# Linear attention with keys times queries first, in place of a context state

### What is the reference?

```python
def layer0(Q, KV):                      # weights and biases left out of the list
    q = heads(layer_norm(Q) @ Wq + bq); k = heads(KV @ Wk + bk); v = heads(KV @ Wv + bv)
    x = Q + (join(softmax(q @ k.T / 4) @ v) @ Wo + bo)
    return x + silu(layer_norm(x) @ W1 + b1) @ W2 + b2

def layer1(query, ctx):
    Q_phi, K_phi = elu(query), elu(ctx)
    KV = einsum('bnd,bne->bde', K_phi, ctx)
    Z = 1.0 / (einsum('bnd,bd->bn', Q_phi, K_phi.sum(axis=1)) + 1e-6)
    x = query + einsum('bnd,bde->bne', Q_phi, KV) * Z[..., None]
    return layer_norm(x) * gamma + beta
```

### What was edited?

The product of transposed keys and queries, 120x256 for a batch, is formed first (`mixing`) in the free half of the bank of X that takes the transposed queries. Its high and low parts are then multiplied by the context rows. The context state, its product and its split go. The keys are kept with features on the partitions and computed from the transposed context; raw contexts and keys lie in rings of four. The period's order on TensorE, ScalarE and VectorE is changed around this: `linear_attention` comes after the transposes of the keys, half of the third feed-forward step stands where the state was computed, and VectorE does the first hidden block ahead of the residual. In the first periods, loads are issued in another order, the spreading of the biases moves from VectorE to ScalarE, and the splits of W1 and W2 come later. On the DMA-issuing engine the copies of the keys are issued ahead of the next batch's loads. In the last two batches' periods the order follows the same scheme, in halves for the last batch.

```diff
             def load_c(b):
-                for sem_ in (cT_ps, k_phi_set, c_split):
-                    wait(sp, sem_, number(b) - 1)
-                sp.dma_start(cs[:, b.slot], ctx[bass.ds(number(b), 1)].rearrange("b k d -> k (b d)")
-                             ).then_inc(c_loaded[b.slot], 16)
+                for sem_ in (cT_ps, c_split):
+                    wait(sp, sem_, number(b) - 3)
+                sp.dma_start(cs[:, ring(b)], ctx[bass.ds(number(b), 1)].rearrange("b k d -> k (b d)")
+                             ).then_inc(c_loaded[ring(b)], 16)
+            sp.dma_start(bq_row, bq.rearrange("(a d) -> a d", a=1)).then_inc(bq_loaded, 16)
             load_weight(wqkvo_in[:, 1], Wk, wkv_loaded)
             load_weight(wqkvo_in[:, 2], Wv, wkv_loaded)
-            sp.dma_start(bq_row, bq.rearrange("(a d) -> a d", a=1)).then_inc(bq_loaded, 16)
-            load_x(Batch(0, 1))
-            load_c(Batch(0, 1))
-            load_weight(wqkvo_in[:, 3], Wo, wo_w1_loaded)
-            load_weight(w1_in, W1, wo_w1_loaded)
             for i, v in ((2, bv), (5, ln_ff_g), (6, ln_ff_b)):
                 load_columns(i, v, dense_small_loaded)
             sp.dma_start(b1_row, b1.rearrange("(a d) -> a d", a=1)).then_inc(b1_loaded, 16)
             sp.dma_start(bo_row, bo.rearrange("(a d) -> a d", a=1)).then_inc(dense_small_loaded, 16)
+            load_weight(wqkvo_in[:, 3], Wo, wo_w1_loaded)
+            load_weight(w1_in, W1, wo_w1_loaded)
+            load_x(Batch(0, 1))
+            load_c(Batch(0, 1))
             load_weight(w2_in, W2, w2_loaded)
             for dst, v in ((b2_all, b2), (gamma_all, gamma), (beta_all, beta)):
...
                 new = g is not None and not (isinstance(g.half, int) and g.half == 0)
+                if f is not None:
+                    copy_keys()
...
@@ -305,10 +312,8 @@
                 if new:
                     load_c(g)
                     load_x(g)
-                if f is not None:
-                    copy_keys()
-                    if not is_first(f):
-                        copy_queries()
+                if f is not None and not is_first(f):
+                    copy_queries()
...
+            def mixing(e):
+
+                pe.wait_ge(qpT_split, done(e))
+                pe.wait_ge(kp_split, done(e))
+                split_mm(X[0:LK, 1, LQ:2 * LQ], lambda c, s: (kp_hi, kp_lo)[s][:, c],
+                         lambda c, m: (qpT_hi, qpT_lo)[m][:, c], KD).then_inc(mix_ps, 1)
...
             def linear_attention(e, b, tiles=range(QT)):
-                pe.wait_ge(qpT_split, done(e) + (tiles[0] if is_last(e) else 0))
-                pe.wait_ge(kv_split, done(e, KD))
+                pe.wait_ge(mix_split, done(e) + (tiles[0] if is_last(e) else 0))
+                pe.wait_ge(c_split, done(e))
                 if b is not None:
...
                 for t in tiles:
-                    split_mm(S[:, 2 + t, 0:KVW], lambda c, s: (qpT_hi, qpT_lo)[s][:, c, t * P:(t + 1) * P],
-                             lambda c, m: (kv_hi, kv_lo)[m][:, e.slot, c], KD).then_inc(la_ps, 1)
+                    split_mm(S[:, 2 + t, 0:KVW], lambda _, s: (mix_hi, mix_lo)[s][:, t * P:(t + 1) * P],
+                             lambda _, m: (c_hi, c_lo)[m][:, e.slot], 1).then_inc(la_ps, 1)
...
             def k_columns(f, a, e):
                 pe.wait_ge(k_copied, done(f))
                 if e is not None:
-                    pe.wait_ge(qpT_split, done(e))
+                    pe.wait_ge(mix_split, done(e))
...
+            def x_columns(f, e):
                 pe.wait_ge(xn_set, done(f))
                 if not is_first(f):
                     pe.wait_ge(k_split, done(f))
+                if e is not None:
+                    pe.wait_ge(mix_split, done(e))
                 rows_to_columns(X[:, 1], xn).then_inc(xT_ps, 1)
...
-            def linear_state(b, d, f):
-                pe.wait_ge(kp_split, done(b))
-                pe.wait_ge(c_split, done(b))
-                if d is not None:
-                    pe.wait_ge(act_set, done(d, NU))
-                elif f is not None:
-                    pe.wait_ge(v_copied, done(f))
-                for c in range(KD):
-                    split_mm(X[:, 2 + c, 0:KVW], lambda _, s: (kp_hi, kp_lo)[s][:, c * P:(c + 1) * P],
-                             lambda _, m: (c_hi, c_lo)[m][:, b.slot], 1).then_inc(kv_ps, 1)
...
                 if p == 0:
                     pe.wait_ge(max_stacked, 16 * 2 * done(a))
                     pe.wait_ge(maxT_split, done(a))
-                    if b is not None:
-                        pe.wait_ge(hT_split, done(b))
+                if p == 1 and b is not None:
+                    pe.wait_ge(hT_split, done(b))
...
-            def attend(a, b, f, G):
+            def attend(a, d, f, G):
                 pe.wait_ge(probs_set, done(a, PAIRS, 2 * G + 2))
                 if G == 0:
                     pe.wait_ge(v_copied, done(a))
-                    if b is not None:
-                        pe.wait_ge(kv_split, done(b, KD))
+                    if d is not None:
+                        pe.wait_ge(act_set, done(d, NU))
...
                 if f is not None:
                     context_columns(f, a, d, e)
...
                 elif f is not None:
                     if e is not None:
                         q_phi_columns(e, a)
                     up(0, [0])
                     project_kv(f, a, b)
                     if e is not None:
+                        mixing(e)
+                    up(0, [1])
+                    up(1, [0])
+                    k_columns(f, a, e)
+                    if e is not None:
                         linear_attention(e, b)
-                    up(0, [1])
-                    k_columns(f, a, e)
-                    up(1, [0])
                 if a is not None:
                     if is_first(a):
                         pe.wait_ge(w1_set, 1)
                     scores(a, b, e, 0, 0)
+                up(1, [1])
+                if f is None and e is not None:
+                    linear_attention(e, b)
+                if a is not None:
                     scores(a, b, e, 0, 1)
-                up(1, [1])
                 if b is not None:
...
                     hidden_columns(b, a)
                 if f is not None:
                     down(1)
-                if b is not None:
-                    linear_state(b, d, f)
+                down(2, [0])
                 if a is not None:
                     for p in range(4):
                         scores_T(a, b, p)
-                down(2)
+                down(2, [1])
                 if a is not None:
...
+            def spread_dense():
+                act.wait_ge(dense_small_loaded, DENSE_SMALL_COUNT)
+                act.wait_ge(ones_set, 1)
+                for k in range(KD):
+                    nc.scalar.activation(bv_wide[:, k], ones[:, 0:P], ACT.Identity, scale=cols[:, 2, k:k + 1])
+                act.wait_ge(ff_tilt_set, 2)
+                for k in range(KD):
+                    last = nc.scalar.activation(ff_tilt_wide[:, k], ones[:, 0:P], ACT.Identity, scale=tilt[:, 1, k:k + 1])
+                last.then_inc(dense_spread, 1)
...
+                def keys_exp():
+
+                    act.wait_ge(cT_split, done(f))
+                    wait(act, kp_split, number(f) - 3)
+                    nc.scalar.activation(k_phi[:, ring(f)], X[:, 0, 0:KD * LK].rearrange("p (k q) -> p k q", k=KD),
+                                         ACT.Relu, scale=-1.0).then_inc(c_mined, 1)
+                    act.wait_ge(c_mined, done(f))
+                    nc.scalar.activation(k_phi[:, ring(f)], k_phi[:, ring(f)], ACT.Exp, scale=-1.0).then_inc(c_exped, 1)
+
+                def mixed_high():
+                    act.wait_ge(mix_ps, done(e))
+                    wait(act, la_ps, QT * number(e))
+                    nc.scalar.copy(mix_hi[:], X[0:LK, 1, LQ:2 * LQ]).then_inc(mix_hid, 1)
+
...
                 if e is not None:
                     act.wait_ge(qpT_ps, done(e))
-                    wait(act, la_ps, QT * number(e))
+                    wait(act, mix_ps, number(e))
                     columns_hi(qpT_hi, 1).then_inc(qpT_hid, 1)
+                if f is not None and not is_first(f):
+                    keys_exp()
...
+                        spread_dense()
                     act.wait_ge(kv_rows_ps, done(f))
                     wait(act, k_ps, number(f))
                     nc.scalar.copy(k_rows[:], X[0:LK, 3, 0:D]).then_inc(k_copied, 1)
@@ -755,6 +806,12 @@
                             v_aug[:, f.slot].rearrange("k (i u c) w -> k i c u w", i=2, u=2)[:, i, :, :, 0:DH],
                             X[0:LK, 3, D + i * P:D + (i + 1) * P].rearrange("k (c u e) -> k c u e", c=4, u=2))
                     last.then_inc(v_copied, 1)
+                    if is_first(f):
+                        keys_exp()
+                if is_last(d):
+                    gate(2)
+                if e is not None:
```

(144 more changed lines are left out.)

19 lines of the change are left out of this document (9 added, 10 removed).

### Where does the old version spend its time?

One profiled execution on the slowest core, in us unless ns is written; L12 is line 12 of the kernel. 1 busy time (PEld: TensorE's weight loads), 2 busy tenths in 40 slices (PEclk: granted clock), 3 DMA queues, 4 the chain that ended last, 5 costly groups with the idle time before them and its releaser, 6 DMA issues.

```text
span 888.4 us, 21171 instructions
## 1 busy us (share of the span) xinstructions
PE 846.9 (95%) x7230; PEld 771.3 (87%) x7230; DVE 714.1 (80%) x1640; ACT 551.2 (62%) x1228; POOL 607.8 (68%) x949
## 2 busy tenths in 40 slices
PE   5859999999999999999999999999999999998985
PEld 3548999999999999999999999999999999998885
DVE  4667888888888888888888888888888888887765
ACT  3526666676666666666666676666667666665541
POOL 9234477677677776776777667776776776776765
PEclk9879999999999999999999999999999999999998
DMA  7333344332334433233444322334433133443001
GB/s 215 58 54 65 73 84 85 67 72 60 62 76 85 84 72 78 65 64 60 84 85 84 72 70 61 62 74 84 84 73 79 54 75 59 83 84 68 10 6 36
DMA packets 57680, 63.64 MB, mean 72 GB/s; under 512 B 8035, under 2 KB 45029, under 8 KB 57574
## 3 DMA queue, kind: packets, MB, share of 16 engines
q1 hardware_dynamic: 56870, 61.51, 33.2%
q10 hardware_dynamic: 704, 0.79, 0.7%
HBM read 15.87 MB, written 8.39 MB: 27 GB/s over the span
## 4 chain that ended last, share of the span: by engine, by line
PE 90%; DVE 4%; issue 2%; ACT 2%; POOL 1%; DMA 1%; SPq 0%; POOLq 0%; DVEq 0%; ACTq 0%
PE X L529 19%; PE X L439 19%; PE X L327 17%; PE S L545 7%; PE X L561 6%; PE S L455 6%; PE S L327 5%; PE X L369 4%; PE S L369 2%; PE X L385 1%; PE X L467 1%; POOL a_lo L1270 0%; PE S L352 0%; DMA cnT<-in_L_xattn_bq_dram 0%; POOL x_bo L1299 0%
## 5 line engine op out<-in xcount | busy, mean ns | idle before, releaser
L1270 POOL TENSOR_TENSOR a_lo<-act_f,a_hi 128x512 fp32r<-128x512 f32 x124 | 159.4, 1296 | 82.2 <-ACT a_hi L695 82.2
L828 ACT ACTIVATE probs_all<-S 120x512 f32<-120x512 f32 x256 | 137.9, 599 | 29.9 <-PE S L545 29.9
L439 PE MATMUL X<-hT_lo,w_hi 128*128 128x256 f32 x512 | 150.7, 294 | 1.4 <-DVE S L974 1.4
L529 PE MATMUL X<-w_lo,a_hi 128*128 128x256 f32 x512 | 145.5, 284 | 2.2 <-POOL a_lo L1270 1.5
L939 DVE TENSOR_REDUCE neg_max<-S 128x8 f32<-128x960 f32 x128 | 141.3, 1146 | 6.3 <-PE S L455 4.7
L439 PE MATMUL X<-hT_hi,w_lo 128*128 128x256 f32 x512 | 142.8, 279 | 0.0
L529 PE MATMUL X<-w_hi,a_hi 128*128 128x256 f32 x512 | 142.8, 279 | 0.0
L439 PE MATMUL X<-hT_hi,w_hi 128*128 128x256 f32 x512 | 142.8, 279 | 0.0
L529 PE MATMUL X<-w_hi,a_lo 128*128 128x256 f32 x512 | 142.8, 279 | 0.0
L701 ACT ACTIVATE late<-X 128x512 f32<-128x512 f32 x128 | 75.8, 592 | 99.8 <-PE X L439 99.8
L947 DVE SCALAR_TENSOR_TENSOR act_f<-late,X 128x512 f32<-128x512 f32 x128 | 87.2, 682 | 31.8 <-ACT late L701 30.2
(11 more groups left out here) (167 smaller groups left out, 2383.4 us busy)
## 6 DMA issues: line engine op xcount, KB each, us to landing
q_stack<-q_hi SPq DMA_DIRECT2D x62, 256.0 KB, 5.7
xs<-in_x_dram SPq DMA_DIRECT2D x32, 256.0 KB, 3.0
q_stack<-q_lo SPq DMA_DIRECT2D x31, 256.0 KB, 6.9
out_dram<-x_tiles SPq DMA_DIRECT2D x31, 256.0 KB, 2.1
k_stack<-k_hi SPq DMA_DIRECT2D x128, 60.0 KB, 2.6
cs<-in_ctx_dram SPq DMA_DIRECT2D x32, 120.0 KB, 2.2
k_stack<-k_lo SPq DMA_DIRECT2D x64, 60.0 KB, 2.5
act_f<-in_L_xattn_W_dram SPq DMA_DIRECT2D x1, 1024.0 KB, 7.6
```

The lines of the kernel that those rows point to most:

```text
L439: last = nc.tensor.matmul(o, (w1_hi, w1_lo)[s][:, c, m * P:(m + 1) * P], (hT_hi, hT_lo)[v][:, c], start=(n == 0), stop=(n == len(parts) - 1))
L529: last = nc.tensor.matmul(X[:, 0, t * D:(t + 1) * D], (a_hi, a_lo)[s][:, u, lo:lo + P], (w2_hi, w2_lo)[v][:, 2 * u + i], start=(u == 0 and ...
L828: nc.scalar.activation(probs[:, 2 * p:2 * p + 2], S[0:LK, p % 4].rearrange("k (h q) -> k h q", h=2), ACT.Exp).then_inc(probs_set, 1)
L1270: G.tensor_tensor(a_lo[:, u], act_f[:, u], a_hi[:, u].bitcast(F32), ALU.subtract).then_inc(a_split, 1)
```

### How fast was the old version?

| what | before |
|---|---|
| median of 3 runs | 889.17 us (888.6 to 890.84) |
| the profiled execution's own time | 890.26 us |
| its span in the profile | 888.4 us |
| mean granted TensorE clock | 0.987 of full |
| TensorE (PE) busy | 846.9 us, 95% |
| VectorE (DVE) busy | 714.1 us, 80% |
| GpSimd (POOL) busy | 607.8 us, 68% |
| ScalarE (ACT) busy | 551.2 us, 62% |
| share of the chain that ended last: PE, DVE, ACT | 90%, 4%, 2% |

### What did the forecast say?

TensorE was taken to bound the steady part (busy 299.83 of 300 us), with VectorE close behind. Steady saving, first periods and end gave 889.2 - 8 - 7 + 1 = 875 us, range 861 to 885 us.

### Faster or slower?

New time over old: 1.0184, so slower.

The changed kernel took 907.24 us (median of 4 runs, 904.29 to 907.95) beside 889.95 us for the kernel before, a ratio of 1.0184 with a 95% interval of 1.0169 to 1.0199. It is slower by about 17 us.

A forecast was written before the change was run, and what follows sets the result against it.

The forecast's parts named there:

- The products saved: TensorE's linear attention: twelve products in place of eighteen, 0.72 us off a period, about 22 us if nothing else binds.
- The late linear attention: Steady periods: it ends some 1.5 us later, delaying VectorE's chain and project_q, leaving 0.2 to 0.3 us a period.
- my own terms: VectorE's chain to project_q: 1.5 us later start, about 0.7 us back from the hidden block, 0.18 us of slack.
- the strongest way to the other side: Late residual holds up scores and feed-forward halves by over 0.9 us a period; without start gain, about 896 us.
- The first periods: Chain loses bias spreading (1.13 us, tilt alike) and W1's split (1.87 us); with key copies ahead, 7 us gained.
- The end: Behind the steady periods: the change adds one round trip, about 1 us.

### Why was the prediction wrong?

The forecast was 875 us, between 861 and 885 us, and faster with a chance of 0.89. The changed kernel took 907.24 us, 1.0184 of before. The main cause is that the change puts two pieces of TensorE's fixed list ahead of the results they need, in every steady period: the second half of the scores waits for a residual that the mix's round trip over ScalarE and VectorE made late, and half of a feed-forward step waits for the low part of its operand. They cost 0.47 and 0.59 us a period against 0.67 us saved, and the 28 steady periods make 12.5 of the 17.7 us by which the span grew. Each step of one period, by the distances between starts in the timelines of the two kernels (the mean of 21 periods gives the same to 0.03 us):

| part of the period | before | changed | difference |
|---|---|---|---|
| products of the linear attention (state and attention; mix and attention) | 0.73 + 1.44 us | 0.71 + 0.79 us | -0.67 us |
| second feed-forward step and half of the third | 1.48 + 0.69 us | 2.76 us | +0.59 us |
| first tile's scores and the feed-forward half beside them | 0.90 + 0.71 us | 0.45 + 1.08 + 0.55 us | +0.47 us |
| all else (the rest of the 25.59 and 26.04 us of these periods) | | | +0.06 us |

Undoing one part of the change at a time shows it. With the feed-forward step put back whole the kernel took 893.11 us and its period fell from 26.00 to 25.70 us. With the linear attention in its old place, multiplying what the period before had left, it took 893.33 us, at 25.59 us a period. With both it took 881.74 us, 0.9906 of before, at 25.25 us, under the 25.56 us of before: only then does some of the saved work show.

- The products saved. I took six of eighteen products off, 0.72 us a period. That held: the rows show 0.67 us.
- The late linear attention. I said that it would end some 1.5 us later in the period and that VectorE's chain behind it would start later. That much was right: its last product gave way 4.46 us after the first product of keys and values, in place of 2.83 us. In the kernel before, given this order and nothing else of the change, the period grew from 25.56 to 26.48 us and the time to 916.21 us, though 0.29 us of that is another wait, for ScalarE's copy of the values, which the changed kernel does not have. The step that failed is where I let the delay strike. I followed VectorE's chain to the projection of the queries, and there took 0.4 to 0.5 us; my own terms (1.5 us later, 0.7 us got back, 0.18 us of slack) make 0.62 us, which would have left 0.1 us of the 0.72 us and not 0.2 to 0.3 us. The projection with the transpose of the maxima ahead of it takes 1.62 us in both kernels. The wait came earlier, at the scores' second half, whose first product waits for the residual itself: it started 0.36 us late, and the split scores took 0.1 us more. I had named that wait only as the strongest way to the other side.
- The term that was missing. I left out altogether that half of the third feed-forward step had moved into the place of the state's products. In the rows of before that step's low part on GpSimd could have been followed; in the changed kernel it comes 3.9 us after the transpose of the maxima, and the half step's turn is 0.43 us before that. So "0.2 to 0.3 us a period is left" of the saving became 0.44 us a period lost, 12.5 us in 28 periods where I had forecast a gain of 6 to 9 us.
- The first periods. I took 7 us, from work that leaves VectorE's and ScalarE's part of the chain; 1.2 us came in the profiled execution. The work did leave the chain, but copies took its place. In the changed kernel's chain that ended last, in the first periods (start us, us, what), TensorE now waits for copies into the stacks of keys and queries:

```profile
20.38 8.46 DMA k_stack<-k_hi
...
33.68 1.52 SPq L300
...
37.16 0.70 SPq L310
37.90 2.22 DMA q_stack<-maxT_lo
40.17 4.12 PE S L558 x16
44.29 3.31 PE X L574 x32
```

  Line 300 issues the copies of the keys and line 310 those of the row maxima. The key copies that were moved ahead of a stalled load also stand ahead of the maxima in the same list, and the first transposed scores start at 40.17 us, behind them. In the three runs built on the changed kernel with its first periods as they are, the first full period began between 70.86 and 72.80 us, where the changed kernel's began at 73.82 us and that of the kernel before at 75.00 us; so in these profiles the gain varies between 1.2 and 4.1 us. Whether the copies alone cost the rest of the 7 us was not tested.
- The end. I took +1 us for one more round trip of the mix in the last batch, and it was +6.4 us. More than half of it is in the first period without a new batch, where TensorE has less of its own work to fill in. From one batch's first feed-forward product to the next, the changed kernel took 29.33 us (827.19 to 856.52 us) and the one before 25.86 us (815.34 to 841.20 us). Its rows in the changed kernel, the timeline's waits and then two stretches with the granted clock (after the busy times):

```profile
835.16 0.76 PE L476 MATMUL S<-k_stack,q_stack 96*128 96x240 f32 x4 [1.58 <-DVE x_tiles L1010]
847.80 0.39 PE L542 MATMUL X<-w_lo,a_hi 128*128 128x256 f32 x1 [1.67 <-POOL a_lo L1324]
```

```profile
835.00:842.00 7.00, 6.84 (x45) 6.84 (x46) 6.11 (x11) 0.80 (x2) 2.59 (x5) 0.76 0.01 2
848.00:855.70 7.70, 7.70 (x68) 6.86 (x71) 3.73 (x11) 4.71 (x10) 6.89 (x12) 0.78 0.00 0
```

  They are the same two waits, at 1.58 and 1.67 us where the kernel before has 0.92 and 0.22 us, and the granted clock is at its lower level for part of both stretches behind them. Two runs take these apart. The one with the linear attention back in its old place leaves this period's order as it is in the changed kernel, since that edit holds only while new batches come; its two waits were 1.58 and 1.39 us, its clock was full, and the period took 26.83 us. So about 2.5 us of the 3.5 us in this period go with the lower clock, which these waits don't always bring. With the feed-forward step put back whole, the period took 25.93 us, also at full clock, and the whole part behind the steady periods 98.8 us in place of 104.1 us. How much of the rest of the end is the last batch's extra round trip was not run by itself.
- The range. I gave 0.05 to slower. The lever I knew (0.72 us a period) and the delay I knew (about as large) were of one size, so that even the sign hung on which stage would meet the delay; the range should have reached both sides.

With both waits out the period is still only 0.31 us shorter than before and not 0.67 us. Most of the difference is a third wait, which the moved half step had hidden. It is also a good part of the reason why putting that step back gave 0.30 us and not 0.59 us. TensorE's weight load (PEld) for the first transposed scores, in the run with both edits:

```profile
314.73 1.00 PEld L558 LDWEIGHTS S<-q_stack,k_stack 100*120 100x120 f32 x8 [0.17 <-DMA q_stack<-maxT_lo]
```

They wait for the copy of the row maxima into the stack of queries. They start 0.25 us after the product before them in place of 0.12 us, and their second product follows after 0.22 us in place of 0.12 us: 0.23 us in all. In the kernel before, the state's six products stood ahead of them, and the scores started 4.2 us after the transpose of the maxima; here they start 3.6 to 3.7 us after it. So part of the work saved had been covering that copy. What stays open is the remaining 0.1 us, spread over several pieces of under 0.1 us each.

### What carries over to other kernels?

In a pipeline in which every engine goes through a fixed list, work saved on the bounding engine is worth what is left after each of its remaining pieces is set beside the moment at which its operand comes. When a change moves a product later, follow its result to its first reader on the bounding engine, not only along the longest chain; and when a piece is moved forward to fill the gap, follow its operand back through every engine's list. An operand whose chain begins with the bounding engine's own earlier work moves along with that work: here the low part came 3.9 us after TensorE's transpose of the maxima in all six kernels, so that speeding up the rest of the period did not bring it in time, and only a later place in the list did. And before work is taken out, look at what it had been covering.

### What did the runs show of the hardware?

TensorE's idle times in the timeline understate what is lost. A half step that started 0.43 us late shows 0.27 us of idle time, since the product before it still counts as busy; starts have to be compared with the usual distance of 0.12 us. The two waits of the changed kernel add up to 17.9 us of idle time in the table of waits, while by starts and pieces they cost 0.59 and 0.47 us a period, nearly 30 us in 28 periods.

A wait can cost more than its length through the clock, but does not always. In the end part of the changed kernel, after idle times of 1.58 and 1.67 us, the mean granted clock was 0.76 and 0.78, which is a mixture of the two levels of 1.2 and 2.4 GHz, and the twelve products of the output projection took 2.57 us in place of 1.41 us. In the run with the linear attention back in its old place the clock stayed at 1.00 from 813 to 841 us, through idle times of 1.58 and 1.39 us at the same two places, and with the feed-forward step put back whole the same twelve products took 1.42 us behind an idle time of 1.58 us. What decided between the two outcomes is not shown. In the first periods the clock was 0.50 from 36 to 44 us in the changed kernel, and 0.58 in the kernel before. The Trainium skill, "TensorE: Matmul & The Clock Gate", Part 1, says that the clock has these two states; the rows of 0.50 and of 1.00 agree.

The first product of the feed-forward kind after a transpose of float32 rows took 0.20 us to the next start, and those behind it 0.12 us, in all kernels. A change that splits a run of products with such transposes pays about 0.08 us each time. A product that started late was followed late as well: in the changed kernel the half step's first product started at 454.86 us and its second at 455.08 us, 0.22 us later, with no transpose ahead of it. So a wait in these kernels cost about 0.1 us beyond the late start, and whether the transposes as such are the cause of the 0.08 us is not shown.
